# Attention with one row of logits per head and image, and its sums over tokens on TensorE

## What was changed

Logits are now one row for each image and head: 128 rows (4 groups of 2 images, 16 rows each, 12 of them used) by 196 columns, each column holding one token of each of two pairs of images. Tokens of the other images get 1e30 added by one bf16 matmul (`others`), so that their exponential is zero. The vector `w_q` is folded into the weights (`fold_score`), so stage 0's logits come straight from the normed tokens. The exponential reads PSUM, with its bias (the minimum of the negated logits) and scale per row, and `accum_out` of ScalarE's activation gives the row sums. The rows are transposed on TensorE (`turn_e`), and `gather` multiplies them by q or k with tokens on partitions, for which q is projected in that layout and k transposed. VectorE picks each head's own part (`match`, `use_glob`). q's residual is added on GpSimd (`bias_q`). One more load (`fold`, 128 x 708) is queued ahead of the last quarter of x. The lists of all engines are reordered, and 13 fewer `fill` matmuls run.

```diff
+            def fold_score():
+                for d in range(2):
+                    for k in range(2):
+                        at = k * FOLD_D + d * DA
+                        last = acc(ps[:, FOLD_BANK, d * OWN:d * OWN + OWN], fold[:, at:at + DA], score[:, k, :], ...)
+            def project_q(half, b):
+                for i in range(2):
+                    o = ps[0:S, bank, i * D:i * D + D]
+                    acc(o, x_a[0], wqkv_hi[:, 0, QKV_Q[i]], i == 0, False)
...
+            def logits_first(half):
+                o = others(half)
+                for i in range(2):
+                    acc(o, hi[:, 0, :], x_a[0], False, False)
...
+            def logits_second(half):
+                o = others(half)
+                for i in range(2):
+                    acc(o, own_m[half][:, i * ROWS:i * ROWS + ROWS], by_member(k[:, 0:A_COLS], i), False, False)
+                acc(o, own_m[half][:, 2 * ROWS:], k[:, A_COLS:], False, True).then_inc(att_logits[1], 1)
+            def turn_e(stage, half):
+                for b in range(2):
+                    last = nc.tensor.transpose(ps[0:S, CHAIN_BANK[half], b * 128:b * 128 + 128],
+                                               prob[half][:, b * S:b * S + S], const("ident"))
+            def gather(stage, half):
+                for g in range(GH):
+                    acc(ps[:, bank, g * OWN:g * OWN + OWN], t[:, b, ROW_A[i]], eT[half][:, b, i * OWN:i * OWN + OWN], ...)
+                for b in range(2):
+                    last = acc(ps[:, bank, at:at + 2 * OWN], t[:, b, ROW_B], eT[half][:, b, :], False, True)
...
             def att_exps(stage, half):
-                e = att[half]["e"]
-                nc.scalar.activation(e[:], e[:], ACT.Exp).then_inc(att_exp[stage], 1)
+                nc.scalar.activation(prob[half][:], ps[:, CHAIN_BANK[half], 0:B_COLS], ACT.Exp, bias=bias,
+                                     scale=scale, accum_out=acol[:, half, stage, 2:3]).then_inc(att_exp[stage], 1)
...
-            def softmax_shift(stage, half):
-                nc.vector.tensor_reduce(col(half, stage, 0)..., lg, AX.X, ALU.max)
-                nc.vector.tensor_tensor(quads(e[:]), lg, spread(col(half, stage, 0)), ALU.subtract)
+            def lowest(stage, half):
+                nc.vector.tensor_reduce(acol[:, half, stage, 0:1], ps[:, CHAIN_BANK[half], 0:B_COLS], AX.X, ALU.min)
+                if stage == 1:
+                    nc.vector.tensor_tensor(acol[:, half, 1, 1:2], acol[:, half, 1, 0:1], acol[:, half, 0, 3:4], ALU.mult)
             def softmax_sum(stage, half):
-                nc.vector.tensor_reduce(col(half, stage, 1), att[half]["e"][:], AX.X, ALU.add)
-                nc.vector.reciprocal(col(half, stage, 3), col(half, stage, 1))
-            def softmax_mean(stage, half):
-                nc.vector.tensor_reduce(col(half, stage, 2), att[half]["w"][:], AX.X, ALU.add)
-                nc.vector.tensor_tensor(col(half, stage, 4), col(half, stage, 2), col(half, stage, 3), ALU.mult)
-                nc.vector.tensor_tensor(quads(att[half]["w"][:]), quads(att[half][src][:]), spread(col(half, stage, 4)), ALU.mult)
+                nc.vector.reciprocal(acol[:, half, stage, 3:4], acol[:, half, stage, 2:3])
+                if stage == 0:
+                    nc.vector.tensor_scalar(acol[:, half, 0, 4:5], acol[:, half, 0, 3:4], -1.0, None, ALU.mult)
+                else:
+                    nc.vector.tensor_scalar(prob[half][:], prob[half][:], acol[:, half, 1, 3:4], None, ALU.mult)
+            def match(half):        # two products, 128 x 128 each
+            def use_glob(half):     # two products 128 x 128, two reductions, then v *= glob in two parts
...
-                nc.gpsimd.tensor_tensor(att[half]["w"][:], att[half]["e"][:], att[half][src][:], ALU.mult)
+            def bias_q(p):          # h += q, two additions on GpSimd
...                                 # VectorE's list, from the second half on
+            lowest(1, 0)
+            softmax_sum(1, 0)
+            lowest(0, 1)
+            hold_kt(0)
+            hold_kt(1)
+            softmax_sum(0, 1)
+            use_glob(0)
+            match(1)
+            split_in_b(0)
+            lowest(1, 1)
+            softmax_sum(1, 1)
             norm_stats(4)
             norm_stats(5)
+            use_glob(1)
+            norm_stats(6)
+            norm_stats(7)
             route_shifts(0)
             route_first(0)
-            norm_stats(6)
-            norm_stats(7)
+            norm_apply(7)
             route_second(0)
-            norm_apply(7)
...                                 # TensorE's list, from the second half on
+            logits_second(0)
+            project_q(1, 0)
+            logits_first(1)
+            turn_k(0, 0)
+            turn_k(0, 1)
+            turn_e(1, 0)
+            project_q(1, 1)
+            turn_e(0, 1)
+            gather(1, 0)
+            project_ka(1)
+            gather(0, 1)
+            project_kvb(1)
+            out_a(0)
+            logits_second(1)
+            turn_k(1, 0)
+            turn_k(1, 1)
+            out_b(0)
+            project_va(1)
+            fill(2, 6)
+            turn_e(1, 1)
+            fill(1, 6)
+            gather(1, 1)
...                                 # ScalarE: the split of expert 1's input weights moves
-            split_in(1)             # from ahead of route_exps(1)
...
+            split_in(1)             # to behind slots_lo(3)
```

More of the change, by code:

```diff
@@ L41 @@
 A_COLS = 2 * B_COLS
[L45 to L49, removed]
+QKV_Q = (slice(DB, DB + D), slice(0, D))
+QKV_COLS = {"ka": 2 * DA, "kvb": 3 * DA, "va": 4 * DA}
+QKV_SPLIT = (slice(0, 2 * DA), slice(2 * DA, 4 * DA), slice(4 * DA, 5 * DA))
+QKV_W = 5 * DA
+ROW_A = (slice(0, DA), slice(2 * DA, 3 * DA))
+ROW_B = slice(DA, 2 * DA)
+HD16 = 16
+OWN = 2 * HD16
+ROWS = GH * OWN
+FOLD_D = DA + 2 * DB
+OTHERS = 1e30
 SMALL = {}
@@ L83, with build @@
 WEXP = WO + FT * D
-def build(nc, x_in, wtok_in, wqkv_in, small_in, wexp_in, wexp_b_in, out):
+def build(nc, x_in, wtok_in, wqkv_in, fold_in, small_in, wexp_in, wexp_b_in, out):
     ctx = ExitStack()
@@ L155, in build, with attention_tensors @@
         xnt_b = sb("xnt_b", [128, G * S], F32R, early)
[L156 to L161, removed]
+        acol = sb("acol", [128, 2, 2, 5], F32, early)
+        glob = sb("glob", [128, 2, NB], F32, early)
+        score_part = [sb(f"score_{p}", [128, 2, 2, ROWS], F32R, early) for p in ("hi", "lo")]
+        prob = [sb(f"prob{half}", [128, B_COLS], F32, early) for half in range(2)]
+        eT = [sb(f"eT{half}", [S, 2, 2 * OWN], F32, early) for half in range(2)]
+        own_m = [sb(f"own_m{half}", [128, 3 * ROWS], F32, early) for half in range(2)]
+        q_rows = [sb("q_rows0", [S, 2, 2 * D], F32, early), None]
+        def attention_tensors(half):
+            return {n: sb(f"{n}{half}", [128, NB, N_TOK], F32, early) for n in "kv"}, sb(f"k_rows{half}", [S, 2, 2 * D], F32, early)
         unsplit = ExitStack()
@@ L201, in build @@
         cast_ready = sem("cast_ready")
-        blk_ready = sem("blk_ready")
+        fold_loaded = sem("fold_loaded")
+        masks_ready = sem("masks_ready")
+        zeroed = sem("zeroed")
+        score_ready = sem("score_ready")
+        match_ready = sem("match_ready")
+        fold_psum = sem("fold_psum")
+        score_hi = sem("score_hi")
+        score_lo = sem("score_lo")
         tok_ready = sem("tok_ready")
@@ L405, in mm, with acc @@
                 return nc.tensor.matmul(o, a, b, start=first, stop=last)
+            def acc(o, a, b, first, last):
+                return nc.tensor.matmul(o, a, b, start=first, stop=last, skip_group_check=True)
             def mm3(o, a, b, first, last):
@@ L445, in turn @@
                 pe.wait_ge(*normed(g, 0))
-                if g in (4, 5):
-                    pe.wait_ge(att_shift[0], 1)
-                elif g >= 2:
+                if g >= 2:
                     pe.wait_ge(xnt_lo_ready, g - 1)
                 transposed(g, tr_ready)
-            def project(j, half):
-                bank = PROJ_BANK[j][half]
-                pe.wait_ge(xnt_lo_ready, GH * (half + 1))
[L457 to L462, removed]
-                if half == 0:
-                    pe.wait_ge(qkv_lo, 1 + "qkv".index(j))
-                tokens = slice(TH * half, TH * half + A_COLS)
[L468 to L483, removed]
@@ L485, in logits @@
-            def logits(stage, half):
-                bank = LOGIT_BANK[stage][half]
+            def fold_score():
+                pe.wait_ge(fold_loaded, 16)
+                pe.wait_ge(score_ready, 2)
+                for d in range(2):
+                    for k in range(2):
+                        at = k * FOLD_D + d * DA
+                        last = acc(ps[:, FOLD_BANK, d * OWN:d * OWN + OWN], fold[:, at:at + DA], score[:, k, :],
+                                   d == 0 and k == 0, k == 1)
+                last.then_inc(fold_psum, 1)
@@ new lines, in project_q @@
```

(199 more changed lines are left out.)

345 lines of the change are left out of this document (193 added, 152 removed).

## The computation

```python
def _L0_attn_ref(x, Wqkv, Wp, bp, w_q, w_k):          # x (16, 49, 192), the layer norm of h
    qkv = x @ Wqkv.T
    q, k, v = ...                                     # (16, 12, 49, 16) each
    alpha = softmax(einsum('bhnc,hc->bhn', q, w_q) * SCALE, axis=-1)       # over the 49 tokens
    global_q = einsum('bhn,bhnc->bhc', alpha, q)
    beta = softmax(einsum('bhnc,hc->bhn', global_q[:, :, None, :] * k, w_k) * SCALE, axis=-1)
    global_k = einsum('bhn,bhnc->bhc', beta, k)
    u = global_k[:, :, None, :] * v
    return u_flat @ Wp.T + bp + q_flat
h = h + _L0_attn_ref(_layernorm(h), ...)
h = h + _L0_ffn_ref(_layernorm(h), ...)               # router, top 2 of 8 experts
```

## Where the time went without the edit

| what | us |
|---|---|
| time, median of 2 runs (139.15 and 143.09) | 141.12 |
| time of the profiled execution | 138.89 |
| its span | 137.3 |
| PE busy | 122.6 (89%) |
| DVE busy | 94.0 (68%) |
| ACT busy | 72.3 (53%) |
| POOL busy | 74.4 (54%) |

### One profiled run, no edit

How to read it: one execution, slowest core, us unless ns; L and a number is a source line. 1 busy time by engine, 2 the same in 40 slices (tenths; PEclk the granted TensorE clock), 3 DMA queues, 4 the chain that set the end, 5 groups by cost and what they waited for, 6 DMA issues and landing times.

```text
span 137.3 us, 2489 instructions
## 1 busy us (share of the span) xinstructions
PE 122.6 (89%) x880; PEld 107.5 (78%) x884; DVE 94.0 (68%) x230; ACT 72.3 (53%) x156; POOL 74.4 (54%) x73
## 2 busy tenths in 40 slices
PE   5899799787859899998869989999999999999990
PEld 2599597663757476486468989999999999999980
DVE  3046996996788978988767896838383929284360
ACT  0347566037472677389345760959494949472200
POOL 3054204773647764829991048396969696970000
PEclk9999999999999999997799999999999999999999
DMA  4999992000130050000000405648787855413315
GB/s 133 366 410 416 282 298 89 0 0 2 39 140 0 0 172 0 0 0 2 5 0 2 158 19 159 184 102 244 216 264 201 281 162 184 95 27 85 81 40 162
DMA packets 9015, 17.24 MB, mean 126 GB/s; under 512 B 1020, under 2 KB 5292, under 8 KB 9004
## 3 DMA queue, kind: packets, MB, share of 16 engines
q1 hardware_dynamic: 8449, 16.70, 39.4%
q10 hardware_dynamic: 555, 0.39, 0.9%
HBM read 13.90 MB, written 0.60 MB: 106 GB/s over the span
## 4 chain that ended last, share of the span: by engine, by line
PE 52%; DVE 23%; ACT 9%; POOL 6%; issue 4%; DMA 3%; SPq 1%; POOLq 0%; DVEq 0%; ACTq 0%
PE ps L405 26%; PE ps L509 23%; DMA wtok<-wtok_dram 3%; POOL rstd L1309 2%; POOL wtok_part_lo L1384 2%; DVE acol L1029 2%; DVE e L1034 2%; DVE xn L1001 2%; ACT e L822 2%; DVE whereT L1191 2%; DVE res L1294 1%; ACT xn L850 1%; DVE row_gate L1193 1%; DVE stats L992 1%; DVE w L1054 1%
## 5 line engine op out<-in xcount | busy, mean ns | idle before, releaser
L1333 POOL TENSOR_TENSOR wexp<-raw,wexp 128x768 fp32r<-128x768 f32 (+1 forms) x15 | 37.7, 2513 | 17.8 <-ACT wexp L878 13.8
L509 PE MATMUL ps<-wexp,h_hi 128*120 128x384 f32 x96 | 27.4, 353 | 0.2 <-DVE h_lo L1137 0.2
L405 PE MATMUL ps<-ei_hi,wexp 128*128 128x240 f32 x96 | 24.4, 279 | 1.3 <-ACT ei_hi L867 1.1
L509 PE MATMUL ps<-wexp,h_lo 128*120 128x192 f32 x96 | 24.1, 251 | 0.0
L405 PEld LDWEIGHTS ps<-ei_hi,wexp 128*128 128x128 f32 x96 | 18.1, 189 | 1.7 <-ACT ei_hi L867 1.2
L1162 DVE SCALAR_TENSOR_TENSOR y_rest<-ps,slot_gate,y 120x192 f32<-120x192 f32 x16 | 6.1, 414 | 18.1 <-ACT y L909 18.1
L509 PEld LDWEIGHTS ps<-wexp,h_lo 128*120 128x120 f32 x96 | 17.7, 184 | 0.0
L509 PEld LDWEIGHTS ps<-wexp,h_hi 128*120 128x120 f32 x96 | 17.4, 181 | 0.3 <-issue 0.3
L891 ACT ACTIVATE h_hi<-ps 128x480 fp32r<-128x480 f32 x24 | 13.0, 564 | 6.8 <-PE ps L405 6.8
L405 PE MATMUL ps<-filler 128*128 128x512 bf16 x44 | 14.0, 450 | 1.9 <-DVE filler L1211 1.5
L909 ACT ACTIVATE y<-ps,slot_gate 120x192 fp32r<-120x192 f32 x16 | 6.0, 419 | 17.3 <-PE ps L509 14.6
(11 more groups left out here) (141 smaller groups left out, 296.5 us busy)
## 6 DMA issues: line engine op xcount, KB each, us to landing
raw<-wexp_dram SPq DMA_DIRECT2D x8, 576.0 KB, 5.4
raw<-wexp_dram SPq DMA_DIRECT2D x8, 384.0 KB, 3.6
y_all<-y SPq DMA_DIRECT2D x27, 90.0 KB, 2.8
x<-x_dram SPq DMA_DIRECT2D x3, 588.0 KB, 6.8
raw_b<-wexp_b_dram SPq DMA_DIRECT2D x8, 192.0 KB, 4.1
small<-small_dram SPq DMA_DIRECT2D x1, 628.0 KB, 9.8
x<-x_dram SPq DMA_DIRECT2D x2, 294.0 KB, 3.8
wtok<-wtok_dram SPq DMA_DIRECT2D x2, 288.0 KB, 3.5
```

Source lines behind the costliest of these rows:

```text
L405: return nc.tensor.matmul(o, a, b, start=first, stop=last)
L509: return nc.tensor.matmul(o, a, b, start=first, stop=last, skip_group_check=True)
L1333: nc.gpsimd.tensor_tensor(w[e % 2][:, 1, a:b], raw[:, e % 2, a:b], w[e % 2][:, 0, a:b].bitcast(F32), ALU.subtract).then_inc(done, 1)
```

## Timing with the edit

The kernel now needs 2.9% more time.

The changed kernel takes 142.96 us (median of 11 runs, 142.33 to 144.01), the kernel before 141.01 us (median of 10, 138.69 to 143.09). The ratio is 1.029, 95% interval 1.025 to 1.033: slower. It compares fast runs alone, which leaves out six of the ten of the kernel before (140.78 to 143.09 us) and none of the changed one; the quotient of the medians of all runs is 1.014. The profiled execution took 142.8 us, its span is 141.0 us against 137.3 us.

What follows compares the result with a forecast made beforehand. VectorE was taken to bound the attention; about 7 us less VectorE time but a chain longer in trips put the last product 2.5 us earlier, so 138.9 us less 2.5 gives 136.4 us, range 132.5 to 140.5.

Steps and rivals of the forecast that it cites:

- the second half's tokens: Attention, second half: its tokens, turned at 34.7 us in the kernel before, come about 2 us earlier.
- its chain as 18 us: Attention, second half, from its tokens to the last product: about as long as before, 18 us.
- the last product as 2.5 us earlier: End of the second half's attention, 53.35 us in the kernel before: about 2.5 us earlier.
- VectorE's busy time: Attention on VectorE: 15 us of passes removed, some 4 us a half added, so about 7 us goes.
- transpose, copy and gather: Attention, each stage and half: added trips through TensorE and a copy out of PSUM, some 2 us a stage.
- the routing stretch of 15 us behind it: Routing after the last product: same VectorE work, 15 us, moving earlier with the attention; the experts unchanged.
- The prediction's slower branch: Attention chain waits for ScalarE copies, gaps lower TensorE's clock, last product 2 us later: 141 us; slower by over 2%: 0.13.

## Review

### Why the prediction was wrong

The prediction was 136.4 us, faster; measured was 142.96 us, 1.029 of the kernel before.

**The main cause.** The routing behind the attention was reordered on three engines, and in its new order it takes 21.0 us from the last product to the last one-hot, where it took 14.9 us. With the old order of that part put back on TensorE, VectorE and ScalarE, and the new attention kept, the last one-hot came 3.5 us earlier and the kernel took 141.18 us, 1.007 of the kernel before instead of 1.029. It lost about 2 us again to a low clock at the start of the experts, which the changed kernel does not have there. With six more fillers (matmuls that only keep TensorE busy) besides, the clock stayed at its upper level and the kernel took 139.31 us, 0.998. So the order of the lists carried the loss, and the new attention with its order restored is neither faster nor slower.

**Right: the attention itself.** The prediction took the second half's tokens 2 us earlier (measured 2.2), its chain as 18 us (measured 18.0) and the last product as 2.5 us earlier (measured 2.8). VectorE's busy time from 20 to 56 us fell by 6.5 us, where 7 were expected. That the chain came to 18.0 us is in part luck: transpose, copy and gather were put at some 2 us a stage, and in the last stage 3.7 us passed from the scaled rows (45.1 us) to the first pick (48.9 us), 1.3 of them in TensorE's list behind v's projection and a filler.

**Wrong: "the routing stretch of 15 us behind it has the same VectorE work and moves with it".** The work was the same, its order was not. In the diff `norm_stats(6)` and `(7)` stand ahead of the first choice, and ScalarE's exponential for the router behind the norm of the second half. That norm waited for GpSimd, which was splitting x from 53.7 to 56.5 us. Both were there before at nearly the same times (splits from 53.4 us, the norm at 57.8 us in both kernels), but the exponential came ahead of them. So VectorE stood idle for 2.88 us, and for 2.67 us before that, waiting for the second half's output, which now stands ahead of the first choice. The first choice came at 59.0 us instead of 54.0 us.

**Not in the sum: operations that meet.** Later by 2 us, the first half's one-hots fell on GpSimd's splits and took 2.24 us instead of 1.23 us, the slots ahead of them 0.80 us instead of 0.19 us, and an operation of 0.16 to 0.19 us lasted 1.69 us beside GpSimd's `comb` of 1.81 us (0.90 us before). The Trainium skill, page "SBUF — State Buffer", section "SBUF: two separate sides", says that VectorE and GpSimd share a port pair that one of them holds for a whole instruction, a VectorE operation with two SBUF inputs among those that need it; the trace agrees, the small operation ended 0.05 us after its neighbour. That is also why it was not enough to move the exponential ahead of the norm on ScalarE and the norm's factors ahead of the splits on GpSimd: the 2.88 us gap closed and the choice started 2.9 us earlier, but the splits then stretched two VectorE operations by 1.6 us in all, the last one-hot came only 1.35 us earlier, and the kernel took 142.74 us, 1.023 of the kernel before (the traced execution, 141.73 us, was the fastest of four). The first move alone gave 142.71 us (1.022), the second 143.19 us (1.029).

**Also missed: the attention's gain was not on the path even in the old order.** With the old order and full clock the last product was 2.6 us earlier than before, but the first choice only 0.5 us and the last one-hot 0.2 us. The router needs the norm of the first half's last groups, and that came no earlier: VectorE took their residual from 46.2 us before and 46.3 us in the changed kernel, and ScalarE had normed them by 50.9 and 51.0 us. Two things on TensorE hold it back. The first half's output comes late, as TensorE now has no idle time from 31 to 46 us and each gather takes 1.3 us of it; the first groups' residual started at 45.1 instead of 42.4 us. And the copies ahead of that norm in ScalarE's list wait for transposes that TensorE makes only behind the last gather, at 49.1 us. Which of the two binds was not tested. In the old order the second half's output stands behind the router on TensorE, so its residual started only 0.2 us earlier than before (54.76 against 54.98 us). I followed the second half's chain and left the first half's out. That the bound had passed from VectorE to TensorE shows in the chain of waits, 67% TensorE after against 52% before.

**The clock.** The prediction's slower branch had gaps lower the clock and the last product come late, 141 us. The product came early. In the changed kernel the clock was at half from 64.3 to 71.1 us (before, from 63.3 to 66.7 us), but mostly under the routing, which waits for VectorE, and the 13.8 us from the last one-hot to the first expert's output matmuls are as before (13.7 us). Filling 2.1 us of TensorE's idle time ahead of it gave 143.31 us, no gain, and the clock fell all the same, so this run does not price the low clock. The clock did cost where matmuls are the path: in the old order with the fillers as they were, TensorE stood idle for 1.5 us before the last dispatches, the clock fell 1.6 us after it worked again, ten matmuls took 2.46 us instead of 1.36 us, and six fillers in that idle time took 1.9 us off the median.

**Left open.** Which of the entries restored on TensorE and VectorE matter most was not separated, nor how much of the loss is the waiting itself and how much the overlaps with GpSimd that it leads to. No run kept the clock up in the changed order, so what the 6.8 us at half clock cost there is argued from the marks and not shown. Nor was the accumulator of ScalarE compared with another way to the row sums; its read took 0.19 us behind exponentials of 0.42 to 0.51 us.

### What to carry to other kernels

When a diff reorders the lists behind the stage it rewrites, walk that part entry by entry: for each moved entry, ask what its input waits for and who stands behind it in the queue. A chain that ends earlier is worth nothing until every other input of the next stage does too; here the other half's last norm came at 51.0 us, against 50.9 us before. And closing a wait moves work: see in the timeline of the other engines what it will then run beside, and whether TensorE is left idle just before matmuls that are the path.

### What the runs showed of the hardware

- A VectorE operation of 0.16 to 0.19 us took 1.69 us beside a GpSimd operation of 1.81 us and ended 0.05 us after it; two one-hots took 2.24 us beside GpSimd's splits and 1.23 us without them, and the split beside them took 1.43 us instead of 1.00 us.
- TensorE's granted clock fell to its lower level after short idle times (2.1 us at 56.4 us and 0.8 us at 63.2 us in the changed kernel, 1.5 us in the one with the old order) and fell while the engine was at work again. Fillers in the 2.1 us gap put the fall off by 1.1 us; in the 1.5 us gap of the other kernel they prevented it, and the first expert's ten matmuls took 1.36 us instead of 2.46 us.
- Four fillers took 1.81 us at the lower clock level (at 69.5 us in the changed kernel) and 1.02 us at the upper one (at 64.9 us in the old order).
- A gather, six full-precision products of 32 or 64 columns with new weights each, takes 1.3 us on TensorE (12 weight load records of 192 ns, overlapping), more than the ten matmuls of 192 columns in split precision beside it (0.88 us).
